# Output stage of a two-layer convolution block: x1's tiles in the second layer's group buffers, both stages in one block

**Trace summary.** How to read it: one execution, slowest core, us unless ns; L and a number is a source line. 1 busy time by engine, 2 the same in 40 slices (tenths; PEclk the granted TensorE clock), 3 DMA queues, 4 the chain that set the end, 5 groups by cost and what they waited for, 6 DMA issues and landing times. The chain is left out here.

```text
span 1263.2 us, 12219 instructions; the slowest of 8 cores (1250.6 to 1263.2 us)
## 1 busy us (share of the span) xinstructions
PE 1061.8 (84%) x4146; PEld 642.5 (51%) x4146; DVE 997.4 (79%) x1416; ACT 771.0 (61%) x868; POOL 419.2 (33%) x355
## 2 busy tenths in 40 slices
PE   6777069989989898989898998933999999987986
PEld 3322045656555555556565655512454444437886
DVE  2777749999999999999999999933778888753433
ACT  2777646766676766667676667610566666774442
POOL 0455623131313122221313131302344444425775
PEclk9666569999999999999999999975899999997998
DMA  7689650342152233530534214029677777618998
GB/s 218 232 305 316 212 159 17 109 144 81 62 179 92 91 105 108 162 108 32 164 108 139 87 62 145 17 92 201 151 175 175 175 175 176 148 42 207 322 301 236
DMA packets 123612, 190.36 MB, mean 151 GB/s; under 512 B 3890, under 2 KB 96972, under 8 KB 117406
## 3 DMA queue, kind: packets, MB, share of 16 engines
q1 hardware_dynamic: 123550, 189.58, 51.2%
HBM read 117.47 MB, written 72.09 MB: 150 GB/s over the span
## 5 line engine op out<-in xcount | busy, mean ns | idle before, releaser
L1010 PE MATMUL pC<-xn,tp 112*128 112x512 f32 x512 | 235.1, 613 | 0.0
L845 POOL TENSOR_TENSOR tmp<-fi 128x512 f32<-128x512 f32 x32 | 40.7, 1271 | 497.6 <-DVE n L824 482.9
L1195 POOL TENSOR_SCALAR xn<-xg,rstd_x,nmr_x 112x1024 f32<-112x1024 f32 (+1 forms) x128 | 105.8, 846 | 200.4 <-PE pC L1010 115.8
L1010 PEld LDWEIGHTS pC<-xn,tp 112*128 112x128 f32 x512 | 96.9, 195 | 109.9 <-issue 107.6
L632 PE MATMUL pZ<-n,nident 128*128 128x512 f32 x192 | 97.3, 616 | 60.4 <-DVE n L823 60.3
L721 ACT ACTIVATE tmp<-tmp 128x512 f32<-128x512 f32 x128 | 77.1, 626 | 99.8 <-POOL tmp L848 98.8
L603 PE MATMUL pZ<-first,xnT 128*128 128x256 f32 x512 | 134.9, 387 | 0.0
L1164 DVE TENSOR_TENSOR hs<-zt,pC 64x512 f32<-64x512 f32 x128 | 86.8, 679 | 30.3 <-ACT zt L1055 27.7
L701 ACT ACTIVATE fi<-pZ 128x1024 f32<-128x1024 f32 x64 | 65.5, 1024 | 73.4 <-PE pZ L603 72.9
L603 PEld LDWEIGHTS pZ<-first,xnT 128*128 128x128 f32 x512 | 99.7, 195 | 20.1 <-issue 0.7
L1055 ACT ACTIVATE zt<-pC 64x512 f32<-64x512 f32 x128 | 75.8, 593 | 55.8 <-PE pC L1010 44.7
(11 more groups left out here) (147 smaller groups left out, 2292.4 us busy)
## 6 DMA issues: line engine op xcount, KB each, us to landing
xg<-x SPq DMA_DIRECT2D x32, 896.0 KB, 7.1
stage<-tabs SPq DMA_DIRECT2D x16, 1280.0 KB, 7.7
stage<-in_x SPq DMA_DIRECT2D x8, 2048.0 KB, 11.4
stage<-in_x SPq DMA_DIRECT2D x16, 1024.0 KB, 10.4
x<-ot SPq DMA_DIRECT2D x8, 2048.0 KB
x1t<-x1n SPq DMA_DIRECT2D x32, 512.0 KB, 10.1
out_y<-x1t SPq DMA_DIRECT2D x32, 512.0 KB, 7.6
tp<-in_taps SPq DMA_DIRECT2D x32, 448.0 KB, 4.0
```

Of the source, the lines that this page charges most:

```text
L1010: last = pe.matmul(pC[c // 2 % NPS][:, c % 2, :, :], tp[g % NTP][:, cc, dist, :], xn[g % 2][:, cc, :, :, dist:dist + K], start=dist == 0, ...
L1195: p.tensor_scalar(view(dst[:, 0, b, 0, to:to + 1], [K + 1, BLK], [BLK * B * (K + 1), CG], [1, k1 - k0]), src[:, :, b, :, k0:k1], rstd[0:KI ...
```

**Starting point.**

| | us |
|---|---|
| median of 3 runs | 1259.49 (1259.41 to 1259.6) |
| the profiled execution | 1265.12 |
| span of its slowest core, the profile's | 1263.2 |
| spans of the 8 cores | 1250.6 to 1263.2 |

**Reference program.**

```python
def reference(x, ...):                     # x: (16, 128, 128, 128) f32, NHWC
    # layer 0: recurrence with gates from x @ W, coefficients from FFTs of 7x7 kernels
    x = x + _L0_conv_ref(_gn(x), ...)
    # layer 1
    x = x + _L1_conv_ref(_gn(x), A_kernel, B_kernel, gate_A_kernel, gate_B_kernel, W_out, b_out, 8)
    return x

def _gn(v, G=32, eps=1e-5):                # mean and variance over h, w and the 4 channels of a group
    ...
def _L1_conv_ref(x, ...):                  # all convolutions 7x7, circular, by channel
    gate_A = sigmoid(conv(gA, x)); gate_B = sigmoid(conv(gB, x))
    a_t = conv(A, ones) * gate_A;  b_t = conv(B, x) * gate_B
    log_z = -softplus(-a_t); log_coeffs = -softplus(a_t)
    log_values = log_z + log(softplus(b_t) + EPS)
    h = exp(scan of 8 equal steps)         # log space
    return h @ W_out + b_out
```

**Modification.**

`output` is gone as a function and a block. Its instructions stand behind the second layer's on each engine, in one block. The x1 tiles lie in the 5 `xg` and the 2 `xn` buffers, which now span 128 partitions, the transposed `hT` in `zt`, and its two pairs of PSUM tiles in two of the `pC` tiles. The first five loads wait until GpSimd has normalised the group that held the buffer, the next two until the convolution has read theirs; load t + 5 stands behind the store of tile t. TensorE waits for the last product into `hs` and for the last softplus. The steps' arithmetic is as before. `turn`, `product` and `corner` are moved without an edit.

```diff
-def layer1(nc, x1, x1n, taps, hs, s):
+def layer1(nc, x1, x1n, taps, hs, y, s):
...
+    TILES = BLK
+    KQ = 4
+    STEPS = K // KQ
+    NX = NXG + 2
+    LATE = 2
...
-        xg = [sb(f"xg{i}", [KIN, BLK, B, CG, K]) for i in range(NXG)]
-        xn = [sb(f"xn{i}", [KIN, CG, B, BLK, K + 1]) for i in range(2)]
+        xg_all = [sb(f"xg{i}", [P, BLK, B, CG, K]) for i in range(NXG)]
+        xn_all = [sb(f"xn{i}", [P, CG, B, BLK, K + 1]) for i in range(2)]
+        xg, xn = [t[0:KIN] for t in xg_all], [t[0:KIN] for t in xn_all]
...
+        xt = [view(t[:, 0, 0, 0, 0:1], [C, K], [1, C]) for t in [xg_all[(G - NXG + i) % NXG] for i in range(NXG)] + [xn_all[(G - 2 + i) % 2] for i in range(2)]]
+        hT = [view(t[:, 0, 0:1], [P, KQ], [HR, B], [1, HR]) for t in zt]
+        pT, pO = ([view(pC[i][:, j, 0, 0:1], [P, KQ], [1, P]) for j in range(2)] for i in ((PAIRS - 3) % NPS, (PAIRS - 2) % NPS))
+        x_in, y_out = ([sem(f"{n}{i}") for i in range(NX)] for n in ("x1_in", "y_out"))
+        pe_T, pe_O, a_done, c_done, v_done, p_done, plus_done = (sem(n) for n in ("pe_T", "pe_O", "da_done", "dc_done", "dv_done", "dp_done", "plus_done"))
...
+            def load_rest(t):
+                if t >= NX:
+                    sp.wait_ge(y_out[t % NX], 16 * B * (t // NX))
+                for b in range(B):
+                    sp.dma_start(xt[t % NX][b * HR:(b + 1) * HR, :, :], x1n[b, t * OH:(t + 1) * OH].rearrange("h r k c -> (h r) k c")).then_inc(x_in[t % NX], 16)
+
+            for t in range(NXG):
+                sp.wait_ge(xn_done, KN * (G - NXG + t + 1))
+                load_rest(t)
+            for t in range(2):
+                sp.wait_ge(conv_done, CG * (G - 2 + t + 1))
+                load_rest(NXG + t)
+            for t in range(TILES):
+                sp.wait_ge(v_done, (t + 1) * STEPS)
+                for b in range(B):
+                    sp.dma_start(y[b, t * OH:(t + 1) * OH].rearrange("h r k c -> (h r) k c"), xt[t % NX][b * HR:(b + 1) * HR, :, :]).then_inc(y_out[t % NX], 16)
+                if NX <= t + NX - LATE < TILES:
+                    load_rest(t + NX - LATE)
+            for i in range(NX):
+                sp.wait_ge(y_out[i], 16 * B * len(range(i, TILES, NX)))
...
+            def turn(n):
+                if n >= 2:
+                    pe.wait_ge(a_done, n - 1)
+                for k in range(KQ):
+                    last = pe.transpose(pT[n % 2][:, k, :], hs[:, :, n * KQ + k], s["ident"][:, :])
...
+            pe.wait_ge(bt_done, B * PAIRS)
+            pe.wait_ge(plus_done, LAST + 1)
+            turn(0)
+            for n in range(TILES * STEPS):
+                if n + 1 < TILES * STEPS:
+                    turn(n + 1)
+                product(n)
...
-                act.activation(z, z, ACT.Softplus)
+                act.activation(z, z, ACT.Softplus).then_inc(plus_done, 1)
...
             plus(logged(LAST))
+            for n in range(TILES * STEPS):
+                act.wait_ge(pe_T, n + 1)
+                if n >= 2:
+                    act.wait_ge(pe_O, n - 1)
+                act.activation(flat(hT[n % 2][:, :, :, :]), flat(pT[n % 2][:, :, :]), ACT.Identity,
+                               bias=s["bias_o"][:, :], scale=s["scale_o"][:, :]).then_inc(a_done, 1)
...
+            corner(0)
+            for n in range(TILES * STEPS):
+                t, kq = divmod(n, STEPS)
+                if n + 1 < TILES * STEPS:
+                    corner(n + 1)
+                v.wait_ge(p_done, n + 1)
+                v.wait_ge(pe_O, n + 1)
+                dst = flat(xt[t % NX][:, kq * KQ:(kq + 1) * KQ, :])
+                v.tensor_tensor(dst, dst, flat(pO[n % 2][:, :, :]), ALU.add).then_inc(v_done, 1)
...
-def output(nc, x1n, hs, y, s):
...
-    NX, EARLY = 5, 3
...
-        xt = [sb(f"x1t{i}", [P, K, C]) for i in range(NX)]
-        hT = [sb(f"hT{i}", [P, KQ, B, HR]) for i in range(2)]
-        pT = [ctx.enter_context(nc.psum_tensor(f"dT{i}", [P, KQ, P], F32)) for i in range(2)]
-        pO = [ctx.enter_context(nc.psum_tensor(f"dO{i}", [P, KQ, C], F32)) for i in range(2)]
...
-            def load(t):
-                if t >= NX:
-                    sp.wait_ge(y_out[t % NX], 16 * B * (t // NX))
-                for b in range(B):
-                    sp.dma_start(xt[t % NX][b * HR:(b + 1) * HR, :, :], x1n[b, t * OH:(t + 1) * OH].rearrange("h r k c -> (h r) k c")).then_inc(x_in[t % NX], 16)
-
-            for t in range(EARLY):
-                load(t)
-            for t in range(TILES):
-                sp.wait_ge(v_done, (t + 1) * STEPS)
-                for b in range(B):
-                    sp.dma_start(y[b, t * OH:(t + 1) * OH].rearrange("h r k c -> (h r) k c"), xt[t % NX][b * HR:(b + 1) * HR, :, :]).then_inc(y_out[t % NX], 16)
-                if t + EARLY < TILES:
-                    load(t + EARLY)
...
+                t, kq = divmod(n, STEPS)
+                if kq == 0:
+                    p.wait_ge(x_in[t % NX], (t // NX + 1) * 16 * B)
+                dst = xt[t % NX][:, kq * KQ:(kq + 1) * KQ, :]
+                p.tensor_tensor(dst, dst, view(s["b_o"][:, 0:1], [0, KQ], [1, C]), ALU.add).then_inc(p_done, 1)
...
-        layer1(nc, x1, x1n, d["taps"], hs, s)
-        output(nc, x1n, hs, y, s)
+        layer1(nc, x1, x1n, d["taps"], hs, y, s)
```

More of the change, by code:

```diff
@@ L901, in layer1 @@
         pe_c, a_c, v_c = sem("pe_corner"), sem("a_corner"), sem("v_corner")
-        block = ctx.enter_context(nc.Block())
+        xt = [view(t[:, 0, 0, 0, 0:1], [C, K], [1, C]) for t in [xg_all[(G - NXG + i) % NXG] for i in range(NXG)] + [xn_all[(G - 2 + i) % 2] for i in range(2)]]
[3 more added lines that the diff above has]
+        pe_T, pe_O, a_done, c_done, v_done, p_done, plus_done = (sem(n) for n in ("pe_T", "pe_O", "da_done", "dc_done", "dv_done", "dp_done", "plus_done"))
+        block = ctx.enter_context(nc.Block())
+        corners = {}
+        for t in range(TILES):
+            for kq in range(STEPS):
+                found = []
+                for blk, o0, no, i0 in ((0, 0, EDGE + 1, EDGE), (BLK - 1, OH - EDGE, EDGE, 0)):
+                    for k, r0, nr, j0 in ((0, 0, EDGE + 1, EDGE), (K - 1, R - EDGE, EDGE, 0)):
+                        if blk == t and k // KQ == kq:
+                            found += [(o0, no, i0, k % KQ, r0, nr, j0, b) for b in range(B)]
+                corners[t * STEPS + kq] = found
+        fixed = [0]
+        for n in range(TILES * STEPS):
+            fixed.append(fixed[-1] + len(corners[n]))
         S_STEPS = "dev sq ds m2 var ve rs nmr".split()
@@ L1023, in _, with product @@
                     variance(vars_at[q - LEAD])
+            def turn(n):
[3 more added lines that the diff above has]
+                    last = pe.transpose(pT[n % 2][:, k, :], hs[:, :, n * KQ + k], s["ident"][:, :])
+                last.then_inc(pe_T, 1)
+            def product(n):
+                if n >= 2:
+                    pe.wait_ge(v_done, n - 1)
+                pe.wait_ge(a_done, n + 1)
+                if fixed[n + 1] > fixed[n]:
+                    pe.wait_ge(c_done, fixed[n + 1])
+                for k in range(KQ):
+                    last = pe.matmul(pO[n % 2][:, k, :], flat(hT[n % 2][:, k, :, :]), s["wout"][:, :], start=True, stop=True)
+                last.then_inc(pe_O, 1)
+            pe.wait_ge(bt_done, B * PAIRS)
[5 more added lines that the diff above has]
+                product(n)
         @block.scalar
@@ L1182, in _, with corner @@
             v.wait_ge(v_c, 6 + TAPS * TAPS + 7)
+            def corner(n):
+                for o0, no, i0, k, r0, nr, j0, b in corners[n]:
+                    v.wait_ge(a_done, n + 1)
+                    h = view(hT[n % 2][:, k, b, o0 * R + r0:o0 * R + r0 + 1], [R, no], [1, nr])
+                    v.tensor_tensor(h, h, view(s["corner"][:, j0, b, i0:i0 + 1], [1, no], [TAPS * B, nr]), ALU.mult).then_inc(c_done, 1)
+            corner(0)
+            for n in range(TILES * STEPS):
+                t, kq = divmod(n, STEPS)
[5 more added lines that the diff above has]
+                v.tensor_tensor(dst, dst, flat(pO[n % 2][:, :, :]), ALU.add).then_inc(v_done, 1)
         @block.gpsimd
@@ L1196, in _ @@
                                         src[:, :, b, :, k0:k1], rstd[0:KIN, b, g:g + 1], nmr[0:KIN, b, g:g + 1], ALU.mult, ALU.add).then_inc(xn_done, 1)
-def output(nc, x1n, hs, y, s):
-    TILES = BLK
-    KQ = 4
-    STEPS = K // KQ
-    NX, EARLY = 5, 3
[L1205 to L1210, removed]
-        xt = [sb(f"x1t{i}", [P, K, C]) for i in range(NX)]
-        hT = [sb(f"hT{i}", [P, KQ, B, HR]) for i in range(2)]
-        pT = [ctx.enter_context(nc.psum_tensor(f"dT{i}", [P, KQ, P], F32)) for i in range(2)]
-        pO = [ctx.enter_context(nc.psum_tensor(f"dO{i}", [P, KQ, C], F32)) for i in range(2)]
[L1216 to L1220, removed]
-        for t in range(TILES):
[L1222 to L1234, removed]
-            def load(t):
-                if t >= NX:
```

(12 more changed lines are left out.)

**Effect.** Run time went down by 0.5%.

The changed kernel takes 1253.18 us (median of 20 runs), the kernel before 1260.51 us (median of 20) in the same series. The ratio is 0.995, interval 0.9928 to 0.9972. It is faster, by about 6 us (0.5%), but that is less than half of the 18 us forecast, and the time lies outside the range of 1237 to 1249 us. In a second series it took 1250.96 us against 1259.26, ratio 0.9936 (0.9915 to 0.9958).

The account below looks back on a forecast made before the run. It took TensorE to bound the output: product 1 ends at 1145.07 us, 62 steps reach 1236.5, last add 0.7 and store 6.6 give 1244 against the profile's 1263.2; 19 us saved, one taken back: 1241.5 us, range 1237 to 1249.

Parts of the forecast that it names:

- TensorE becomes the limit of the output: Output stage: TensorE, not the load loop, sets the pace; a step is 0.58 us transposes plus 0.89 products, 1.47.
- The loop of load, bias add and last add: Output stage: 18 to 22 us per three tiles before; over five tiles 4 us a tile, GpSimd 5.1, TensorE 5.9.
- the 9 loads and 16 stores that are left: Output stage: remaining transfers of 1.05 MB, 26 MB, take 80 us at 326 GB/s, less than TensorE needs.
- GpSimd's adds start before the stage: Before the output stage: seven early loads let GpSimd's bias adds start before 1139 us, not at 1146.8.
- the last softplus does not move: End of layer 1: last softplus still ends at 1139.06 us, TensorE idle before it; product 1 ends at 1145.07.
- The danger: Early loads and adds delay last taps and VectorE's reads, loop stays 7 us a tile, end 1264 us; slower: chance 0.02.
- 62 steps of 1.47 to 1.48 us after that: Output stage: from product 1's end at 1145.07 us, 62 more TensorE steps run to 1236.5 us.
- The sum: Product 1's end at 1145.07, 62 steps to 1236.5, last add 0.7, last store 6.6: 1244 us.
- one more microsecond back: Middle of the output: one of the 19 us saved is taken back for late loads, load and store asking 356 GB/s.
- The base: The profile before, with its span ending at 1263.2 us, against which 1244 us gave a saving of 19 us.

**Why the gain came, and why it was less than half of what was forecast.**

**The main cause of the gain is that the loop of loads no longer sets the pace of the output; TensorE does.** Before, a load was issued three tiles ahead, and VectorE's last add, the next load, GpSimd's bias add and the last add again made a loop of about 7 us a tile, while TensorE needs 5.9. With seven buffers, seven early loads and five tiles of lead the products of the output run at 1.48 us a step, TensorE is full for 70 us, and the 63 steps from the first product to the last take 98.1 us, not 109.8. Both the lead and the early loads are needed. With the early loads kept but the lead put back to three, the kernel was as slow as before (ratio 1.001, 0.9985 to 1.0035). With the five tiles of lead kept and the seven loads issued only behind the last softplus, the ratio was 0.9981 (0.9964 to 0.9998): the DMA engines, full until near the end, then set the time. How the gain divides between the two is not shown, since both of these kernels also differ from the change in how GpSimd's adds meet VectorE's work.

**The main cause of the shortfall is that GpSimd's early bias adds shut VectorE out.** The loads that come early let GpSimd start its adds during the last products of layer 1, where VectorE computes the corner coefficients: factors for a few elements of the first and last tiles, made by small operations whose operands all lie in SBUF. Beside the adds they take 1.15 to 1.27 us and not 0.21 to 0.26. The first product of the output waits for them: 14.1 us behind the convolution's end, not 9.5 (means of the eight cores). With GpSimd's adds kept away from all corner work of the first tile, and nothing else changed (loads, buffers and lead as in the change), it is 9.4 us again, the stretch from the convolution's end to the end of the span falls from 121.0 to 113.0 us, and the kernel takes 1244.74 us, ratio to before 0.9875 (0.9854 to 0.9897). Fourteen additions put on GpSimd in the kernel before, with no load moved, made one such operation last 5.47 us and not 0.34, and the first product came 5.1 us later. The Trainium skill, SBUF — State Buffer, section "Who interferes with whom", says that "A DVE instruction with two SBUF inputs contends with a GpSimd instruction that reads SBUF", and that one with at most one SBUF input, outside the modes that use two ports, does not. The traces agree: VectorE's add of the product in PSUM stays at 0.69 us with GpSimd busy without a break. The last of the six operations has one tensor operand only, in SBUF, and was slowed as well (1.15 us, 0.21 before); the trace does not show its mode.

Point by point:

- *TensorE becomes the limit of the output, at 1.47 to 1.48 us a step.* Right. It is full from 1160 to 1230 us, and the chain that ended last is its own.
- *The loop of load, bias add and last add, over five tiles and not three, falls below TensorE's pace, and the 9 loads and 16 stores that are left fit beside it.* Right; VectorE waited 2.7 us in all for GpSimd on core 7.
- *GpSimd's adds start before the stage, and the last softplus does not move; the product of the second step (product 1, counted from 0) ends where it did.* This is the step that failed. GpSimd's adds did start early, but the last softplus came about 0.6 us later as a mean (0.9 on core 3), and the first product moved back by 4.6 us (14.1 - 9.5), since the operations that it waits for were slowed. The danger was named, early bias adds that hold up VectorE's reads, but with loss of the whole gain and no price of its own in the sum; it was a certain cost of middle size.
- *62 steps of 1.47 to 1.48 us after that.* Right from the seventh step to the last tile, but too short at both ends: from first to last product it took 98.1 us. With the adds apart it is 94.9. Of the 3.3 us between them 2.0 lie in the first six steps. There a corner product of the first tile met the adds again (that step took 3.4 us on core 3, 1148.31 to 1151.69), and TensorE, idle for 8.04 and then 4.45 us on core 3, had a granted clock of 0.57 from 1140 to 1150 us, most of it at 1.2 GHz of its 2.4; products 0 and 1 started 2.69 us apart, 2.43 with the adds apart. The other 1.3 lie almost all in the last tile, where corner products met adds in both kernels (at most 2.9 us long in the change, 0.9 with the adds apart). The added waits do not act there directly, and in a second trace of the changed kernel this part is only 0.5 us, so that it is not shown to be theirs.
- *The sum.* From the convolution's end it had 12.8 us to the end of product 1, 91.5 for the steps, 0.7 for the last add and 6.6 for the last store: 111.6. Measured 121.0; with the adds apart 113.0. The difference of 8.0 is 4.7 in the first product and 3.3 between the products. Of the remaining 1.4 about 0.9 lie in the 62 steps, which took 92.4 us. The prediction took one more microsecond back for loads that come late in the middle; with the adds apart the middle ran at 1.48 us a step, so that this microsecond covered the slow ends by luck.
- *The base.* The profile before is of a core with 131.0 us in this stretch, where the eight cores' mean is 128.2. A saving read against the slowest core of one execution was 2.8 us too large.

In words of time: forecast 18 us, of which 14.5 were there to be had (1259.26 to 1244.74) and 8.3 came in the same series (1250.96). So 6.2 of the 9.7 us that were missing are those that holding GpSimd's adds back regained.

**What to carry to other kernels.**

Work that starts earlier also runs beside other work than before: list, for each engine that gets a head start, what the others do in that stretch, and look for VectorE operations with all operands in SBUF beside GpSimd operations that read SBUF. Keep GpSimd's long runs of adds without gaps away from small VectorE operations that TensorE waits for; the waits on a semaphore that did it here cost about half a microsecond in one step. In this kernel more lead and earlier loads each brought next to nothing without the other, and the number to size them with is the DMA rate of loads alone, which can be well under that of loads and stores.

**What the runs showed of the hardware that was not expected.**

- A VectorE operation with its operands in SBUF can be kept out by a whole run of GpSimd adds, not by one of them: 29.6 us for a pair of operations of 128 x 12 elements, ended with a run of 28 adds; 9.6 us and 5.5 us in two other kernels, both also ending with GpSimd's run. On most cores of the changed kernel the same kind of operation got in after one add (1.15 to 1.3 us), and in the kernel before, too, a corner product of the first tile lasted up to 1.3 us beside the adds. What decides between the two stays open. The Trainium skill, SBUF — State Buffer, section "SBUF: two separate sides", has whichever of the two starts first hold the shared ports "for the whole instruction"; here the wait went over many instructions, and the measurement decides.
- With loads alone the DMA engines were full at 220 to 228 GB/s, with loads and stores together at 294 to 389 GB/s (changed kernel, core 3), with a share of about 1.0 in both.
- Cores that differ by up to 29.5 us in one execution at nearly the same granted clock (0.930 and 0.933 against 0.938 to 0.942) can come from such a wait on single cores: TensorE stood idle for 29.1 us on one of them, and its granted clock was 0.50 from 1150 to 1170 us.
